# A transformer block with two attentions and experts: first stage and attention joined in one block, with four small reorderings

### What is the reference?

```python
xn = layernorm(x)                                      # no weights
a  = layernorm(xn) * ln1_w + ln1_b
q, v = a @ Wqk_t, a @ Wv_t                             # 16 heads of 16 features
logits = (2*q@q.T - |q|^2 - |q|^2.T) / 4 * tau         # per head, 2048 x 2048
x1 = xn + (softmax(logits) @ v) @ Wo_t * gamma1
x2 = x1 + channel_attention(layernorm(x1, ln2)) * gamma2    # 8 heads over channels
router = xn @ router_W + router_b                      # one of 8 experts per token
expert = gate * (relu(xn @ W1[e] + b1[e]) @ W2[e] + b2[e])
out = x + x2 + expert
```

### What was edited?

The five instruction streams of the first stage become functions, and each is called at the start of the same engine's stream in the attention block. So the two stages are one block, without the end and the start of a block between them. PE gets four waits ahead of its first logits, ACT one ahead of its seventh Exp, and DVE two ahead of the first turn of a head, for what the block's end stood for.

Beside that:

- `split_w` of group 6 stands ahead of the wait for the last copies of v and of the router logits.
- The first group: PE's `shift_q` stands behind `product_q`, and ACT copies z and makes xn before it spreads the bias.
- The late constants' wait and scaling stand behind the first head's `norm_o`.
- The clearing of the Gram banks goes; the first product into each bank has the `start` flag.

The diff, cut to its core (indentation of the moved functions left out):

```diff
-        with nc.Block() as block:
-            @block.sync
-            def _(sp):
+        def sync_before_attention(sp):
...
     nc.vector.tensor_tensor(rinv, rinv, rs_all[:, 0], ALU.mult).then_inc(rinv_step, 1)
     dve.wait_ge(rinv_step, 2)
+    split_w(GROUPS - 2, 0)
     dve.wait_ge(v_taken, GT * GROUPS)
...
                               ).then_inc(lg_ready, 1)
-    split_w(GROUPS - 2, 0)
...
     last.then_inc(weights_scaled, 1)
+    for k in range(KC):
+        take_turned(0, 0, k)
+    make_xn(0, 0)
     act.wait_ge(consts_made, 1)
     act.wait_ge(const_loaded, 16 * N_CONST)
...
     last.then_inc(shift_spread, 1)
-    for k in range(KC):
-        take_turned(0, 0, k)
     act.wait_ge(shifts_ready, 1)
     nc.scalar.copy(bq[:, :], ps[:, 7, 0:KC]).then_inc(shifts_taken, 1)
-    make_xn(0, 0)
     act.wait_ge(shifts_taken, 1)
...
         product_q(G, par)
         if first:
+            shift_q()
             shift_v()
...
     for k in range(KC):
         turn(0, 0, k)
-    shift_q()
     pe.wait_ge(weights_scaled, 1)
...
         def turn_o(head):
             at_least(nc.vector, o_ready, head)
+            if head == 0:
+                for par in range(2):
+                    nc.vector.wait_ge(w_stored[par], 2 * 16 * GROUPS // 2)
...
             def _(act):
+                act_before_attention(act)
...
                 for q in range(HALVES):
+                    if q == DEEP - 2:
+                        act.wait_ge(lg_ready, 1)
...
-                dve.wait_ge(late_loaded, 16 * N_LATE)
+                def late_constants():
+                    dve.wait_ge(late_loaded, 16 * N_LATE)
...
                     if ends:
                         norm_o(head)
                         head += 1
+                        if head == 1:
+                            late_constants()
...
                 taken = takings(plan)
+                pe.wait_ge(tr_taken, KC * GROUPS)
+                pe.wait_ge(q_taken, KC * GROUPS)
+                pe.wait_ge(v_taken, GT * GROUPS)
+                pe.wait_ge(w_taken, GROUPS)
                 for q in range(BUFFERS):
                     logits(q)
...
-                nc.vector.memset(ps[:, 4:6], 0.0).then_inc(gram_cleared, 1)
...
                         nc.tensor.matmul(bank[:, 0:D], a2g[:, par, t, 0:P], a2g[:, par, t],
-                                         start=False, stop=False, skip_group_check=True)
+                                         start=(G % GB == 0 and t == 0), stop=False, skip_group_check=True)
...
-                pe.wait_ge(gram_cleared, 1)
```

More of the change, by code:

```diff
@@ L834, in _ @@
             def _(sp):
+                sync_before_attention(sp)
                 def load_stack(head):
@@ L906, in _ @@
             def _(pool):
+                pool_before_attention(pool)
                 def copy_v(head):
@@ L962, in _ @@
             def _(dve):
+                dve_before_attention(dve)
                 nc.vector.memset(ps[:, AV], 0.0).then_inc(o_cleared, 1)
@@ L1048, in _ @@
                 nc.vector.tensor_copy(pos_u[:, :], mx).then_inc(routed, 1)
-                dve.wait_ge(late_loaded, 16 * N_LATE)
-                mark(nc.vector.tensor_tensor(wo[:, :, :], wo[:, :, :],
-                                             g1r[:, :].unsqueeze(1).broadcast_to([P, KC, D]), ALU.mult))
-                mark(nc.vector.tensor_scalar(tauc[:, :], tauc[:, :], CQ_SCALE, None, ALU.mult))
-                mark(nc.vector.tensor_reduce(diag[:, :], ident[:, :].rearrange("p (a b) -> p b a", b=CD), AX.X, ALU.add))
+                def late_constants():
+                    dve.wait_ge(late_loaded, 16 * N_LATE)
+                    mark(nc.vector.tensor_tensor(wo[:, :, :], wo[:, :, :],
+                                                 g1r[:, :].unsqueeze(1).broadcast_to([P, KC, D]), ALU.mult))
+                    mark(nc.vector.tensor_scalar(tauc[:, :], tauc[:, :], CQ_SCALE, None, ALU.mult))
+                    mark(nc.vector.tensor_reduce(diag[:, :], ident[:, :].rearrange("p (a b) -> p b a", b=CD), AX.X, ALU.add))
                 plan = expert_plan()
@@ L1076, in _ @@
                         head += 1
+                        if head == 1:
+                            late_constants()
             @block.tensor
             def _(pe):
+                pe_before_attention(pe)
                 def logits(q):
@@ L1225, in build @@
         x_added = sem("x_added")
-        gram_cleared = sem("gram_cleared")
         gram_done = sem("gram_done")
```

575 lines of the change are left out of this document (285 added, 290 removed).

### Where does the old version spend its time?

One profiled execution on the slowest core, in us unless ns is written; L12 is line 12 of the kernel. 1 busy time (PEld: TensorE's weight loads), 2 busy tenths in 40 slices (PEclk: granted clock), 3 DMA queues, 4 the chain that ended last, 5 costly groups with the idle time before them and its releaser, 6 DMA issues. The chain is left out here.

```text
span 1314.9 us, 42599 instructions
## 1 busy us (share of the span) xinstructions
PE 1263.5 (96%) x18291; PEld 722.2 (55%) x18291; DVE 476.0 (36%) x1238; ACT 1052.9 (80%) x1198; POOL 221.5 (17%) x310
## 2 busy tenths in 40 slices
PE   6989799999999999999999999999999999998978
PEld 4544335555555555555555555555555555556867
DVE  4964102322322222223223222222222222225977
ACT  5759799888888888888888888988888888882221
POOL 3211720111111110111111110100111111103860
PEclk9999899999999999999999999999999999999999
DMA  5569484474456456446546464555565664733333
GB/s 180 206 185 259 146 235 104 116 184 122 120 149 166 120 131 184 120 120 181 130 124 140 147 146 120 163 128 126 142 155 116 142 174 119 214 112 125 110 96 128
DMA packets 161331, 193.44 MB, mean 147 GB/s; under 512 B 64024, under 2 KB 128536, under 8 KB 157688
## 3 DMA queue, kind: packets, MB, share of 16 engines
q1 hardware_dynamic: 152104, 173.03, 49.3%
q0 software_dynamic: 9040, 17.71, 4.9%
HBM read 154.63 MB, written 35.95 MB: 145 GB/s over the span
## 5 line engine op out<-in xcount | busy, mean ns | idle before, releaser
L958 ACT ACTIVATE shared<-ps 128x1024 f32<-128x1024 f32 x1024 | 970.8, 1038 | 125.6 <-PE ps L1089 125.4
L1112 PE MATMUL ps<-shared,work 128*17 128x256 f32 x7680 | 479.3, 380 | 0.5 <-issue 0.5
L1089 PE MATMUL ps<-mov,stat 52*128 52x512 f32 x2048 | 342.3, 433 | 10.3 <-ACT shared L958 5.9
L980 DVE TENSOR_TENSOR work<-ps,work 128x256 f32<-128x256 f32 x268 | 113.8, 425 | 572.1 <-PE ps L1134 569.0
L1112 PEld LDWEIGHTS ps<-shared,work 128*17 128x17 f32 x7680 | 219.3, 98 | 152.8 <-issue 30.6
L1089 PEld LDWEIGHTS ps<-mov,stat 52*128 52x128 f32 x2048 | 167.4, 185 | 189.5 <-issue 125.6
L1125 PE MATMUL ps<-XNW,work 128*32 128x256 f32 x2496 | 197.8, 390 | 0.0
L1134 PE MATMUL ps<-work,XNW 128*32 128x128 f32 x4992 | 192.6, 273 | 0.0
L1134 PEld LDWEIGHTS ps<-work,XNW 128*32 128x32 f32 x4992 | 148.9, 110 | 52.8 <-issue 0.2
L805 POOL DMA_DIRECT2D y_slots<-work x39 | 22.0, 565 | 584.4 <-DVE work L986 563.2
L1125 PEld LDWEIGHTS ps<-XNW,work 128*32 128x32 f32 x2496 | 51.7, 108 | 107.5 <-issue 100.5
(11 more groups left out here) (169 smaller groups left out, 662.2 us busy)
## 6 DMA issues: line engine op xcount, KB each, us to landing
XNW<-in_L_ffn_W_dram SPq DMA_DIRECT2D x78, 1024.0 KB, 6.8
stat<-q_parts SPq DMA_DIRECT2D x192, 128.0 KB
mov<-q_parts SPq DMA_DIRECT2D x192, 64.0 KB
q_parts<-XNW SPq DMA_DIRECT2D x16, 512.0 KB, 5.2
xg<-in_L_attn_x_dram SPq DMA_DIRECT2D x12, 512.0 KB, 4.0
x_slots<-work SPq DMA_DIRECT2D x1, 4992.0 KB, 17.5
early<-x_slots SPq DMA_DIRECT2D x156, 32.0 KB, 2.2
early<-in_L_ffn_b_dram SPq DMA_DIRECT2D x39, 128.0 KB, 8.1
```

Of the source, the lines that this page charges most:

```text
L958: nc.scalar.activation(probs[:, q % DEEP], ps[:, at:at + 2].rearrange("p a b -> p (a b)"), ACT.Exp, scale=head_scale).then_inc(probs_ready, 1)
L980: ins = nc.vector.tensor_tensor(ysb[:, slot], ps[:, EX, 0:D], ysb[:, slot], ALU.add)
L1089: last = nc.tensor.matmul(ps[:, at + r], stat[rows, head % 2, m * P:(m + 1) * P], mov[rows, head % 2, half * 512:(half + 1) * 512], start= ...
L1112: last = nc.tensor.matmul(ps[32 * j:32 * j + VW, AV, half * 256:(half + 1) * 256], Vh[:, head % 2, m], probs[:, q % DEEP, j * 256:(j + 1) ...
```

### How long did it take before?

| | |
|---|---|
| median of 3 executions | 1313.94 us (1313.77 to 1315.37) |
| the profiled execution | 1316.68 us |
| its span, first to last instruction | 1314.9 us |
| PE busy | 1263.5 us (96%) |
| ACT busy | 1052.9 us (80%) |
| DVE busy | 476.0 us (36%) |
| POOL busy | 221.5 us (17%) |
| mean granted clock of TensorE | 0.993 |
| DMA | 193.44 MB, 147 GB/s |

### What did the forecast say?

PE was taken as busy without a break from the experts' start to attention's end, so gains lie before and after. Terms 0 - 3.2 - 0.5 - 7.1 - 3.6 = -14.4 us from median 1313.94 give 1299.5, range 1296.5 to 1306.

### Faster or slower?

Change in run time: -0.82%.

| | before | after |
|---|---|---|
| median, measured side by side | 1313.86 us (4 runs, 1313.01 to 1315.37) | 1303.10 us (4 runs, 1302.64 to 1304.10) |
| the profiled execution | 1316.68 us | 1304.10 us |
| its span | 1314.9 us | 1302.4 us |
| PE busy | 1263.5 us | 1261.9 us |
| mean granted clock | 0.993 | 0.995 |

The ratio is 0.9918 (95% interval 0.9901 to 0.9935), so the kernel is faster by 10.8 us where 14.4 were forecast; 1303.1 lies inside the range. Measured a second time, beside three experiments, the same kernel took 1303.41 us against 1315.54, a ratio of 0.9905 (0.9889 to 0.9920). The two profiled executions differ by 12.6 us. What follows asks three things: whether each step is in the trace, whether each edit earns what the prediction gave it, and where the missing 2 to 4 us are.

A forecast was written before the change was run, and what follows sets the result against it.

The forecast's parts named there:

- Term 1: Hand-over from first stage to attention: earlier split and no block end bring first logits at 93.3 for 96.47, -3.2 us.
- Nobody waits for them today, so I count nothing: Hand-over: second stack and last stores behind the zeros on SP come some 6.7 us earlier, counted as no gain.
- Term 3: Second head: head 0's output turn no longer queues behind the late constants' wait, so ScalarE's gap goes, -7.1 us.
- Term 2: After the hand-over: with a gap of 0.8 us the clock should stay at 2.4 GHz, -0.5 us.
- Term 4: Experts' start: moves by -10.8 us with tile 0 there in time, margin 3.9 us, carried unchanged to attention's end.
- Term 5: Last stage: without clear and wait, projections start 1.95 us sooner and the clock stays, 1.7 more; -3.6 us taken.
- Term 6: First group: q product starts 1.75 us sooner, but q copies wait for the shift; 0, between -0.5 and +1.0 us.
- estimate of 1298.7: First group: dense q product started sooner gets the full clock sooner, 0.76 us less, making the sum 1298.7.
- The slower rival: Second head: head 0's turn waits for w stores queued on SP behind zeros; some 1317 us and up, chance 0.03.

The follow-up runs named there:

- experiment 2: The kernel before, with only the split of w of group 6 moved ahead of the router logits, both blocks kept: 1312.27 us, ratio 0.9983.
- experiment 4: The changed kernel with the other four edits taken back, so only the blocks are joined: 1308.43 us, ratio 0.9946 to the kernel before.
- experiment 1: The kernel before, with only the late constants moved behind the first head's output, plus that turn's wait for the w stores: 1309.34 us, ratio 0.9959.
- experiment 8: The changed kernel with 24 unread products in PE's idle times of the last stage and 14 more at the hand-over: 1306.41 us, ratio 0.9925.
- experiment 9: The changed kernel with 26 unread products on PE ahead of the first turn: 1301.78 us; with 24 more in the last stage: 1300.62 us.
- experiment 3: The kernel before, with only the clearing of the Gram banks and the wait for it taken out: 1311.53 us, ratio 0.9971.
- experiment 5: The kernel before, with only the order of the first group changed on PE and ScalarE: 1315.85 us, ratio 1.0003.

### Why was the prediction right, and where it was wrong?

**Term 1, the hand-over (-3.2): right.** 3.12 in the trace, and experiment 2 divides it as the working did, 2.74 for the order of the split and 0.35 for the block's end.

**"Nobody waits for them today, so I count nothing": wrong.** This sentence, on what SP issues behind the zeros, is the step that failed. VectorE waits for the late constants, and SP issues them behind the zeros, as the prediction's own account of SP's order says further on. Joining the blocks was alone worth 7.1 us (5.4 to 8.8), experiment 4; its trace shows the gap of 7.36 gone and first logits that come no sooner behind the work ahead of them (a wait of 3.92 us for 3.97), so nearly all of it is this wait. No run issues the constants ahead of the zeros, which would be a third way.

**Term 3, the second head (-7.1): right in size, its cause only half of the story.** ScalarE's gap went and nothing took its place, and in the kernel before the move alone does that (experiment 1). But the move was given the whole of it, and in the changed kernel it buys about 1 us, since the other edit had taken most of the wait away. The term fits by luck: one wait that two edits end was counted once, because the other edit's share had been put at nothing. Whoever had taken the working as advice and left out the move would have lost about 1 us instead of 7.

**Term 2, the clock after the hand-over (-0.5): wrong.** "With a gap of 0.8 us the clock should stay": the gap was 0.88 (with one of 1.10 ahead of the w product), and the clock read 0.76 in 95 to 100. What came was 0.3 us from a first Exp that follows its logits sooner, and 0.03 us more of waiting later. In experiment 8 a steady clock there was bought with more than it gave.

**Term 4: right.** Experts 10.59 us sooner for 10.8, and the first tile was there. The middle then lost 0.6 us, which is within its scatter.

**Term 5, the last stage (-3.6): the start right, the part for the clock priced from one execution.** The start and the 32 projections at clock 1.00 came as worked out, in all nine profiles without the clear (7.14 us). But the 1.7 us for the clock was read off one execution: with the clear, the clock fell at this place in two profiles of five (8.86 us) and not in three (7.17). (In the trace before it still reads 1.00 in 1197 to 1198 and 0.81 in the next us, so it fell behind the start of the projections and not, as the working has it, in the idle time.) And without the clear, it fell at the first Gram products in four profiles of six, and in none of the five with the clear; later in the stage it fell in the same four, and in three of the five. The mean length from the first projection on is 98.1 us with the clear and 98.1 without (the eleven numbers under experiment 9). By the traces the earlier start is left, some 2 us. Experiment 3's interval, 2.4 to 5.3, lies above that and holds the forecast; the two do not agree, and what the edit is worth between 2 and 3.6 us stays open.

**Term 6 (0): right**, experiment 5. The estimate of 1298.7, by the Trainium skill, TensorE: Matmul & The Clock Gate, section "What's actually happening", did not come: the product, started sooner, took 6.62 and 6.75 us for 6.74, and on average 6.0 us in the profiles of the new order for 6.1 in those of the old. That section also calls the moment of release variable between runs; the traces agree, with 5.16 to 6.75 us for the same product.

**The sum was set against the wrong number.** In the profiled executions the parts are: hand-over to third head 10.6 for 10.8, the middle +0.6 for 0, the last stage 2.6 for 3.6, together 12.6 for 14.4. The terms were priced in an execution that stood 2.74 us above its median, with a slow first product (6.74, next to the slowest seen) and a fall of the clock at the projections; the execution after stood 1.0 above its own. As I read it, the same sum, taken from the median, takes away delays that the median run does not have: 10.8 and 12.1 us came. This is argued from the traces; how much each place gives in the median run is not measured, as each kernel has one trace or two.

**The slower rival did not come.** The stores of w were issued by 115.03 and the turn waited for no DMA, also in experiment 1, where they stood as late as before. It rested on the order on the queue, that each DMA engine takes the descriptors of one queue in ring order (the Trainium skill, DMA: Bandwidth & Descriptors, section "Queues, rings and completion order"); no run here tests that by itself. What the traces show is the order in which SP issues, and the time it takes: the constants were scaled 38.8 to 41.5 us behind the issue of the zeros in the profiles that waited for them, wherever the zeros stood, and 34.7 to 35.7 us of it had gone by when SP had issued the last of them.

### What carries over to other kernels?

When an edit lets a queue start sooner, walk down everything behind it on that queue and ask who waits for the last of it, and how long the queue's engine takes to issue all that stands before: a wait that another edit is meant to remove may end there, and then the two gains are one. Price what hangs on the clock as a chance with a size, not as a term, and set a sum against the median only if the profiled execution is near it. Where PE is idle for a few us and no one waits for it soon after, products that nobody reads can hold the clock; put them where their own time is covered.

### What did the runs show of the hardware?

- An idle time of 2.22 us ahead of the first Gram product was followed by a fall of the granted clock in the changed kernel and by none in experiment 3, with the same instructions of the last stage before it. In all, a fall at these products followed in four of six profiles without the clear and in none of five with it.
- The clock also fell, to 0.76 in 95 to 100, without an idle time above 1.10 us, where PE was busy for 2.33 us of five in the stretch before.
- The same first product of eight matmuls took 5.16, 5.34, 5.79, 5.81, 6.62 and 6.74 us in executions of kernels that are alike up to there, and 3.67 when PE had worked before it.
- Three loads of 128 KB issued on SP right behind the 4,992 KB of zeros kept SP 14.45 us, three of the same form issued later 1.92.
